# A macaron transformer block on eight cores: one filler ahead of the second factor products, and another order of expert halves and sums at the edges

### What is the reference?

```
x: (16, 512, 128) f32;  D = 128, 16 heads of 64, 8 experts, top 2
x = x + 0.5 * ffn(layernorm(x))        # macaron half
x = x + attention(layernorm(x))        # causal, rotary on half of each head
x = x + 0.5 * ffn(layernorm(x))        # the same expert weights again

ffn(x): probs = softmax(x @ Wr); the 2 largest of 8
        out = sum over the chosen e of probs[e] * (x @ Wi[e] @ Wo[e])
```

### What was edited?

The fillers between the products of the first four experts' factors and those of the second four go from five to one. At edge 0 the order of the eight halves changes: the third tile's first half comes ahead of the first two tiles' second halves, and the fourth tile's first half ahead of the third tile's second. The sums of tiles 2 and 3 at edge 0 are taken in another order: three terms of tile 3, the two paired terms of tile 2, the last term of tile 3. At edge 1 both orders stay as they were. In every sum the start and stop flags now stand once for two tiles, and a paired tile is waited for at each of its terms.

```diff
-WARM_FACTORS = (2, 5)
+WARM_FACTORS = (2, 1)
...
+            EDGE_ORDER = [[(0, 0), (1, 0), (2, 0), (0, 1), (1, 1), (3, 0), (2, 1), (3, 1)],
+                          [(0, 0), (1, 0), (0, 1), (1, 1), (2, 0), (3, 0), (2, 1), (3, 1)]]
+            SUM_ORDER = [[(0, 0), (0, 1), (1, 0), (1, 1)],
+                         [(1, 0), (1, 1), (1, 2), (0, 0), (0, 1), (1, 3)]]
+
             def edge_order(edge):
 
-                return [(t0 + n, c) for t0 in range(0, QT, 2) for c in range(2) for n in range(2)]
+                return EDGE_ORDER[edge]
+
+            def sum_order(edge, t0):
+
+                if edge == 0:
+                    return SUM_ORDER[t0 // 2]
+                return [(n, e) for n in range(2) for e in range(HALF // 2 if t0 + n < PAIRED[edge] else HALF)]
...
                     def edge_sum(edge, t0):
 
-                        for n in range(2):
-                            left = HALF // 2 if t0 + n < PAIRED[edge] else HALF
+                        units = sum_order(edge, t0)
+                        for at, (n, e) in enumerate(units):
                             if t0 + n < PAIRED[edge]:
 
                                 pe.wait_ge(edge_paired, edge_pairs_done(edge, t0 + n))
-                            for e in range(left):
-                                if t0 + n >= PAIRED[edge]:
-
-                                    pe.wait_ge(edge_read_act, edge_gated(edge, t0 + n, e if n else HALF - 1))
-                                mm = pe.matmul(edge_sums(t0)[:, n, :], ident[:, :], Z_edge[:, t0 + n, e],
-                                               start=(e == 0), stop=(e == left - 1), skip_group_check=True)
+                            else:
+
+                                pe.wait_ge(edge_read_act, edge_gated(edge, t0 + n, e if n else HALF - 1))
+                            mm = pe.matmul(edge_sums(t0)[:, n, :], ident[:, :], Z_edge[:, t0 + n, e],
+                                           start=(at == 0), stop=(at == len(units) - 1), skip_group_check=True)
                         mm.then_inc(edge_half_sum, 1)
```

### What did one profiled run look like?

How to read it: one execution, slowest core, us unless ns; L and a number is a source line. 1 busy time by engine, 2 the same in 40 slices (tenths; PEclk the granted TensorE clock), 3 DMA queues, 4 the chain that set the end, 5 groups by cost and what they waited for, 6 DMA issues and landing times.

```text
span 249.1 us, 4477 instructions; the slowest of 8 cores (246.5 to 249.1 us)
## 1 busy us (share of the span) xinstructions
PE 236.8 (95%) x1432; PEld 157.1 (63%) x1432; DVE 183.9 (74%) x622; ACT 158.4 (64%) x488; POOL 120.6 (48%) x116
## 2 busy tenths in 40 slices
PE   7999999789999999989999999899999999999995
PEld 5777665456655758455766575555667665666865
DVE  2777899868966885988565649796674996645694
ACT  2257348486667366667678766878668478585473
POOL 1124747790949567855261705443816070224434
PEclk9999999997999999999999999999999999999999
DMA  5990000000000000000000000000000000000011
GB/s 115 328 319 27 0 0 1 3 0 1 0 3 1 0 3 1 1 0 3 0 3 0 0 4 0 1 0 3 0 1 3 0 0 3 1 0 4 0 32 53
DMA packets 4342, 5.69 MB, mean 23 GB/s; under 512 B 608, under 2 KB 2912, under 8 KB 4192
## 3 DMA queue, kind: packets, MB, share of 16 engines
q1 hardware_dynamic: 3616, 5.18, 6.7%
q10 hardware_dynamic: 704, 0.24, 0.4%
HBM read 4.89 MB, written 0.52 MB: 22 GB/s over the span
## 4 chain that ended last, share of the span: by engine, by line
PE 66%; DVE 12%; ACT 9%; POOL 5%; DMA 3%; issue 3%; SPq 1%; DVEq 0%; POOLq 0%
PE banks L564 14%; PE banks L578 12%; PE banks L601 11%; PE banks L634 6%; ACT probs L820 4%; PE banks L413 4%; DVE probs L1185 3%; PE banks L416 3%; DMA probsT<-in_L_ffn_Wo_dram 3%; PE banks L414 3%; PE banks L535 3%; PE banks L614 2%; PE banks L539 2%; PE banks L536 2%; DVE rot L1143 2%
## 5 line engine op out<-in xcount | busy, mean ns | idle before, releaser
L820 ACT ACTIVATE probs<-probs,negmax 128x512 f32<-128x512 f32 (+3 forms) x128 | 70.5, 555 | 21.9 <-DVE negmax L1185 21.9
L1185 DVE CUSTOM_DVE_ANT_0 probs<-banks,causal 128x512 f32<-128x512 f32 (+3 forms) x128 | 56.0, 486 | 30.9 <-PE banks L564 30.9
L832 ACT ACTIVATE probsT<-banks 128x512 f32<-128x512 f32 (+3 forms) x128 | 48.6, 435 | 31.5 <-PE banks L578 31.2
L1356 POOL TENSOR_TENSOR rot<-rot,tables 128x512 f32<-128x512 f32 x30 | 38.4, 1280 | 59.1 <-DVE rot L1143 57.9
L578 PEld LDWEIGHTS banks<-ident,probs 128*128 128x128 f32 x320 | 35.4, 142 | 30.1 <-issue 15.1
L564 PE MATMUL banks<-rot 64*128 64x512 f32 (+3 forms) x256 | 47.5, 470 | 3.5 <-ACT probsT L832 3.1
L578 PE MATMUL banks<-ident,probs 128*128 128x128 f32 x320 | 47.1, 282 | 0.1
L1362 POOL TENSOR_TENSOR rot<-rot 128x512 f32<-128x512 f32 x30 | 39.0, 1301 | 2.4
L601 PE MATMUL banks<-probsT,V 128*64 128x128 f32 (+3 forms) x256 | 38.2, 439 | 0.0
L564 PEld LDWEIGHTS banks<-rot 64*128 64x128 f32 x256 | 21.0, 187 | 20.5 <-ACT probsT L832 11.0
L820 ACT ACTIVATION_READ_ACCUMULATOR probs<-probs,negmax 128x1 f32 x128 | 24.6, 192 | 0.0
(11 more groups left out here) (108 smaller groups left out, 342.4 us busy)
## 6 DMA issues: line engine op xcount, KB each, us to landing
wn<-in_L_attn_W_qkv_dram SPq DMA_DIRECT2D x1, 1024.0 KB, 9.9
probsT<-in_L_ffn_Wi_dram SPq DMA_DIRECT2D x2, 256.0 KB, 5.2
probsT<-in_L_ffn_Wo_dram SPq DMA_DIRECT2D x2, 256.0 KB, 7.7
wn<-in_L_attn_W_qkv_dram SPq DMA_DIRECT2D x1, 512.0 KB, 11.0
WoT<-in_L_attn_W_o_dram SPq DMA_DIRECT2D x1, 512.0 KB, 11.2
tables<-in_cos_q_dram SPq DMA_DIRECT2D x1, 256.0 KB, 8.1
tables<-in_sin_q_dram SPq DMA_DIRECT2D x1, 256.0 KB, 7.9
tables<-in_cos_k_dram SPq DMA_DIRECT2D x1, 256.0 KB, 8.1
```

The source lines that it names most:

```text
L820: ex = act.activation(probs[:, a, cols], probs[:, a, cols], ACT.Exp, scale=-1.0, bias=negmax[:, a, i:i + 1], accum_out=den[:, p % 2, i, a: ...
L832: cp = act.activation(probsT[:, a, 0:i + 1, i * P:(i + 1) * P], of.rearrange("p (j c) -> p j c", c=P), ACT.Copy)
L1185: mx = dve.tensor_tensor_reduce(probs[:, a, cols], unit_bank(pair, u, a)[:, at:at + (i + 1) * P], causal[:, S - (i + 1) * P:S], -1.0, 3e38 ...
L1356: pool.tensor_tensor(rot[:, r, n + 1, :], rot[:, r, n + 1, :], tables[:, n + 1, :], ALU.mult).then_inc(sin_done, 1)
```

### What were the times without the change?

| quantity | before |
|---|---|
| time, median of 3 runs | 250.47 us (249.19 to 250.92) |
| profiled execution, its own time | 250.9 us |
| its span, slowest of 8 cores | 249.1 us (cores 246.5 to 249.1) |
| TensorE busy | 236.8 us (95%) |
| VectorE busy | 183.9 us (74%) |
| ScalarE busy | 158.4 us (64%) |
| GpSimd busy | 120.6 us (48%) |
| chain that ended last | PE 66%, DVE 12%, ACT 9%, POOL 5%, DMA 3%, issue 3% |

### What was expected?

In the first 22 us a chain over all engines, not TensorE's throughput alone, was taken to set when the attention norm can start. The sum was 250.5 - 1.1 = 249.4 us; the prediction was 249.5 us, range 248.0 to 251.2.

### Faster or slower?

Run time stayed within half a per cent, down by 0.42%.

| quantity | before | after |
|---|---|---|
| time, median of 20 runs each | 250.76 us | 249.50 us |
| ratio after / before | | 0.9958, 95% interval 0.9943 to 0.9972 |
| profiled execution, its own time | 250.9 us | 249.8 us |
| its span, slowest of 8 cores | 249.1 us | 248.0 us |
| PE / DVE / ACT / POOL busy, us | 236.8 / 183.9 / 158.4 / 120.6 | 236.6 / 183.8 / 158.4 / 120.6 |

The kernel became faster by 0.42% (0.28 to 0.57%), which is 1.05 us by the ratio (0.7 to 1.4). No engine's busy time changed by more than 0.2 us. What moved is the order in time. One of the five executions of the experiment with the fillers put back took 279.53 us and was a slow one; its ratio leaves it out.

A forecast was written before the change was run, and what follows sets the result against it.

The forecast's parts named there:

- a gain of 1.1 us: At edge 0, the last addition, at 21.89, comes 1.1 us earlier, and everything behind it moves by as much.
- The fillers, forecast at about 0.35 us for the first half: In the opening, four fillers free 1.0 us of TensorE's queue, but the first half gains only about 0.35 us.
- VectorE ends the low part at 12.32 and the experts start at 12.77 now: First factors: the first half needs their low part, ended at 12.32, and experts start at 12.77, so about 0.35 us.
- the queue time of 1 us: TensorE's queue in the opening: four fillers of 0.25 us each taken away, 1.0 us, not all of it gained.
- The order of the halves: Edge 0: a 0.2 us pause between halves goes; ScalarE's 0.51 us wait goes; the last half ends 0.6 us earlier.
- VectorE's second mix: In the opening on VectorE: its start moves from 17.50 to about 16.85 us.
- a pause of ScalarE in the middle: ScalarE's second run of gating waits 0.51 us for a half; without that wait it starts at about 17.7.
- The last sum: Edge 0: with three tile 3 terms ahead of tile 2's pair, starts about 19.15, not 20.18, ends near 20.75.
- The carry to the end: Behind the opening, TensorE is 95% busy, so an earlier start should be carried to the end; last layer's orders unchanged.
- The clock: Slowest core at 0.76 in 56 to 62 us, costing about 2 us; shifted gaps may remove this or leave it.
- the 248.2 us forecast for that case: Whole kernel: the time if shifted gaps take away the clock's fall in 56 to 62 us, which costs about 2 us.

### Why was the prediction right, and where its terms were off?

**The main cause.** The forecast was 249.5 us with a gain of 1.1 us, from an earlier start of the last addition in the first expert layer; the median came to 249.50 us against 250.76. That the two agree to 0.01 us is luck: the forecast subtracted from 250.5 us, the median of three runs, where twenty gave 250.76, and it read its gain on one of the two cores where the gain was largest (1.0 us, against 0.8 on most). The largest part of the gain is the order of the last sum. Putting the fourth tile's first three terms ahead of the third tile's paired terms took the time from the start of GpSimd's pair to VectorE's last addition from 2.49 to 2.01 us on every core. TensorE now starts this sum at about 19.1 us on three terms that are ready, some 0.4 us before the pair is done at 19.54, and goes through without a wait; before it stood for 0.46 us until the pair was done and then had all twelve passes, 1.60 us, ahead of it. This new order alone in the kernel before gave 0.48 us in the trace and 250.14 us against 250.80 (ratio 0.9967 to 0.9996), and with the old order put back in the changed kernel the time was 250.28 us and the 0.48 us were gone. The other 0.33 us of the typical 0.81 are an earlier pair. The filler count and the order of the halves share them: either edit nearly ends TensorE's wait for the second low part, and taking the fillers also brings the first half 0.1 us forward.

**The fillers, forecast at about 0.35 us for the first half.** The size was about right for the profiled core and too large for most. The prediction's step "VectorE ends the low part at 12.32 and the experts start at 12.77 now" came from the slowest core alone, whose first half stood 1.14 us behind the start of the low part; on five of the other cores it was 0.90 to 0.93 us, and after the change it is 0.83 on all. So the gain at this place was 0.31 us on two cores and 0.07 to 0.10 on five. On those five the high part was ready 0.24 to 0.27 us before the low part started, since VectorE was still ranking the experts, and no filler stands ahead of that. With the five fillers put back the stretch grew by 0.10 us and the time was 249.63 us. The prediction had set aside two thirds of the queue time of 1 us for this cause; it should have been nine tenths.

**The order of the halves, forecast to take a pause of 0.2 us from TensorE and 0.51 us from ScalarE.** Both pauses went as forecast: ScalarE's sixteen gatings run in one piece from 15.53 to 19.78 us, and VectorE's second mix starts at 16.83 where 16.85 was forecast. But the step that a pause of ScalarE in the middle is a gain if it goes was wrong. With the old order of halves back and one filler, ScalarE paused 0.51 us and yet the pair came only 0.03 us later, the whole stretch 0.04 us, and the time was 249.39 us. The new order makes ScalarE's first half fourth instead of third, and its start moves 0.58 us later. What the two edits share is TensorE's wait for the second low part, which the third half needs in the old order: with the old halves and five fillers that half came 2.57 us behind the first low part, with the old halves and one filler after 2.30, as in the changed kernel, and with the new halves and five fillers, where it needs the first factors alone, after 2.39. So with five fillers the new order of halves is worth 0.23 us (9.56 to 9.33, the new sums in both), with one filler 0.04 us. Taking four fillers is worth 0.29 us with the old halves (9.56 to 9.27), and 0.10 us with the new ones.

**The last sum, forecast to start at about 19.15 and end near 20.75.** TensorE's group of both sums ended at 20.73 us, and the last addition started at 20.83. This term was right in size, and in mechanism too: three terms ahead of the pair.

**The carry to the end.** Forecast: all of it, since TensorE is 95% busy behind the opening and the last layer's orders stay. From the last addition to the end of the span the cores whose clock did not fall took 225.6 to 226.1 us before and 225.7 to 225.8 after, so nothing was given back. This part is not always as constant: with the fillers put back one such core took 226.6 us, and two took 226.5 with the new order of sums alone. On these three a VectorE operation on 128x32 elements near 65 us (line 1088) took 1.32 us, against 0.18 or 0.19 on all cores of the changed kernel.

**The clock, forecast as an open term of 2 us.** On core 6 before, TensorE's granted clock goes to half for 3.4 us near 55 us. The changed kernel did not lose this: five of its eight cores had it in the profiled execution, against two before, and 44 of 160 core executions in its 20 runs, against 29 of 144 in the 18 runs of the kernel before that were taken beside the experiments. So the gain is not from fewer falls; whether they became somewhat more frequent is open. A fall costs 1.4 to 1.5 us of a core's span in both kernels (227.2 us from the last addition to the end, against 225.7 before and 225.8 after, medians of the cores without one). The price of 2 us was too high. In the two runs of the changed kernel in which no core had it the time was 248.38 and 248.56 us, beside the 248.2 us forecast for that case, and in the three such runs of the kernel before 249.56 to 250.10: the gain is there without any fall. In 17 of the other 18 runs the slowest core was one with a fall. The comparison by stretches is free of it, and shows the same gain on cores of both kinds.

The 1.26 us between the medians is more than the 0.8 to 1.0 us of the traces; the interval of the ratio, 0.7 to 1.4 us, holds the latter. The spans of all runs say where the rest sits. Cores without a fall went from 247.2 us on average (the same 18 runs) to 246.4, which is the 0.8 us of the opening. Cores with a fall went from 249.0 to 247.6, and one of them is nearly always the slowest. Why these gained more is not shown.

### What carries over to other kernels?

In a sum that collects terms from several engines, put the term that arrives last as near the end as it can stand, and everything that is ready ahead of it: here this was worth 0.48 us with no change in work. Before a gain is booked for work taken out of a queue, read on all cores what the next instruction waits for; the slowest core's trace showed 0.31 us where most had 0.1 or less. A pause that closes in the middle of an engine's work is no gain if its first instruction starts later by as much: follow the last output, and expect two edits that fill the same pause not to add up.

### What did the runs show of the hardware?

TensorE's clock falls on some cores and not on others in the same program at the same place. TensorE in windows of 1 us, kernel before, core 6 (window, its length, PE busy with count, granted clock, DMA share, GB/s):

```profile
52.00:53.00 1.00, 0.09 (x1) 1.00 0.00 0
55.00:56.00 1.00, 1.00 (x5) 0.74 0.00 0
56.00:57.00 1.00, 1.00 (x6) 0.50 0.00 0
57.00:58.00 1.00, 1.00 (x4) 0.50 0.00 0
58.00:59.00 1.00, 1.00 (x3) 0.55 0.00 0
```

The same windows on core 0, in the same execution:

```profile
52.00:53.00 1.00, 0.16 (x2) 1.00 0.00 0
...
55.00:56.00 1.00, 1.00 (x8) 1.00 0.00 0
56.00:57.00 1.00, 1.00 (x7) 1.00 0.00 0
```

Both cores had the same pause of TensorE at 52 us, 0.91 and 0.84 us of that window, and were busy behind it. On core 6 the clock went from 2.4 to 1.2 GHz about 2.4 us after the pause had ended (at 53.07), when the engine was at work again, and came back some 3.4 us later while it stayed busy. In all six kernels profiled the falls came behind this pause, and most cores had the same pause and no fall. The page "TensorE: Matmul & The Clock Gate" of the Trainium skill (Part 1, "What's actually happening") says that the half rate is the default and that activity releases it; by that rule a fall belongs to a pause before it. The rows of core 6 agree in this order; those of core 0, with the same pause and no fall, show that the pause alone does not decide it.

Products of 512 columns at the full clock follow each other at 0.23 us: four of those of the first two halves, each with its own weight load, start at 12.87, 13.10, 13.33 and 13.56 us on core 3 after. The same page (section "Wait — 56ns, not 53.3ns?") of the Trainium skill has 215.7 ns from start to start for this size; 0.23 us in the trace is 6 to 7% above it.
